# Block differences of the adjacency on VectorE instead of GpSimd, and a reordered head, in a gated graph network kernel

**Profiler page.** How to read it: one execution, slowest core, us unless ns; L and a number is a source line. 1 busy time by engine, 2 the same in 40 slices (tenths; PEclk the granted TensorE clock), 3 DMA queues, 4 the chain that set the end, 5 groups by cost and what they waited for, 6 DMA issues and landing times.

```text
span 1210.3 us, 13668 instructions
## 1 busy us (share of the span) xinstructions
PE 1110.3 (92%) x5749; PEld 553.4 (46%) x5749; DVE 651.3 (54%) x949; ACT 353.3 (29%) x521; POOL 175.0 (14%) x73
## 2 busy tenths in 40 slices
PE   2885396899999999999999999999999999999997
PEld 2752142344544444544444454444445444444466
DVE  5759858721761571474265267237327625614777
ACT  3570121210322332232222233223223223222354
POOL 0019669124000000200000010000020000001200
PEclk8877598899999999999999999999999999999998
DMA  8370000000000000000000000000000000003001
GB/s 304 140 279 1 0 1 1 1 1 1 1 1 1 1 1 1 1 1 1 1 1 1 1 1 1 1 1 1 1 1 1 1 1 1 1 1 110 1 1 71
DMA packets 9917, 28.02 MB, mean 23 GB/s; under 512 B 2304, under 2 KB 3968, under 8 KB 7808
## 3 DMA queue, kind: packets, MB, share of 16 engines
q1 hardware_dynamic: 9856, 27.14, 6.1%
HBM read 25.04 MB, written 2.10 MB: 22 GB/s over the span
## 4 chain that ended last, share of the span: by engine, by line
PE 64%; DVE 27%; ACT 7%; issue 1%; DMA 1%; SPq 0%; DVEq 0%; ACTq 0%
PE psum L1291 31%; PE psum L1309 20%; PE psum L1224 7%; DVE psum L916 4%; DVE psum L915 4%; DVE work L905 3%; DVE work L840 3%; ACT psum L534 3%; DVE state_t L934 2%; DVE Lp L947 2%; ACT work L534 1%; DVE work L927 1%; DVE psum L922 1%; ACT work L541 1%; DVE psum L941 1%; DVE state_t L942 1%
## 5 line engine op out<-in xcount | busy, mean ns | idle before, releaser
L1309 PE MATMUL psum<-work,W 128*128 128x512 f16 x2160 | 474.5, 381 | 17.4 <-DVE work L905 17.4
L1309 PEld LDWEIGHTS psum<-work,W 128*128 128x128 f16 x2160 | 212.3, 98 | 270.2 <-issue 22.2
L1291 PE MATMUL psum<-Xu,Lp 128*128 128x512 fp8e4 x896 | 202.4, 386 | 0.0
L1291 PE MATMUL psum<-Xv,Lp 128*128 128x512 fp8e4 x896 | 197.3, 379 | 0.0
L1291 PEld LDWEIGHTS psum<-Xu,Lp 128*128 128x128 f16 x896 | 89.1, 99 | 106.8 <-issue 6.7
L1291 PEld LDWEIGHTS psum<-Xv,Lp 128*128 128x128 f16 x896 | 87.8, 98 | 103.9
L534 ACT ACTIVATE psum<-psum,gate_b,inv 128x512 f32<-128x512 f32 x80 | 60.1, 751 | 243.6 <-DVE psum L916 243.6
L389 POOL TENSOR_TENSOR work<-work 128x512 f32<-128x512 f32 x16 | 20.2, 1264 | 752.5 <-ACT work L480 752.5
L915 DVE SCALAR_TENSOR_TENSOR psum<-work,c_gate,psum 128x512 f32<-128x512 f16 x120 | 89.7, 748 | 25.7 <-PE psum L1309 25.7
L916 DVE SCALAR_TENSOR_TENSOR psum<-work,c_gate,psum 128x512 f32<-128x512 f16 x120 | 90.7, 756 | 4.2
L888 DVE TENSOR_TENSOR work<-psum,work 128x512 f32<-128x512 f32 x16 | 11.1, 691 | 138.6 <-PE psum L1291 138.6
(11 more groups left out here) (164 smaller groups left out, 931.6 us busy)
## 6 DMA issues: line engine op xcount, KB each, us to landing
work<-adj_dram SPq DMA_DIRECT2D x16, 1024.0 KB, 8.1
Xv<-x_dram SPq DMA_DIRECT2D x8, 512.0 KB, 8.3
out_dram<-Xv SPq DMA_DIRECT2D x8, 256.0 KB, 2.1
Xu<-L_gnn_r_W_dram SPq DMA_DIRECT2D x1, 768.0 KB, 4.5
Xu<-L_gnn_z_W_dram SPq DMA_DIRECT2D x1, 768.0 KB, 6.0
Xu<-L_gnn_h_W_dram SPq DMA_DIRECT2D x1, 768.0 KB, 7.4
Xv<-L_gnn_o_W_dram SPq DMA_DIRECT2D x2, 256.0 KB, 3.5
Xu<-L_gnn_in_W_dram SPq DMA_DIRECT2D x1, 256.0 KB, 7.7
```

The source lines that it names most:

```text
L1291: last = mm(bank[SET_BANKS[d][b]], Lp[:, part, piece, i, :], moving(d, p, right, i), start=(fresh and i == 0 and part == HI), stop=(i == H ...
L1309: last = mm(b, W16[:, wp, q, k, m * P:(m + 1) * P], src, start=(first and i == 0 and j == 0), stop=(final and i == len(kts) - 1 and j == 2))
```

**Starting point.**

- time, median of 3 runs: 1211.13 us (1209.31 to 1211.81)
- profiled execution: 1212.04 us, span 1210.3 us
- TensorE busy: 1110.3 us (92%)
- VectorE busy: 651.3 us (54%)
- ScalarE busy: 353.3 us (29%)
- GpSimd busy: 175.0 us (14%)
- mean granted TensorE clock: 0.954

**Reference program.**

```python
h = relu(layernorm(x))
state = h
for _ in range(5):
    s_in, s_out = state @ in_W.T + in_b, state @ out_W.T + out_b
    a_in, a_out = A @ s_in, A.T @ s_out
    a = concat([a_in, a_out, state])
    r, z = sigmoid(a @ r_W.T + r_b), sigmoid(a @ z_W.T + z_b)
    h_hat = tanh(concat([a_in, a_out, r * state]) @ h_W.T + h_b)
    state = (1 - z) * state + z * h_hat
x = x + (tanh(state @ o1_W.T + o1_b) @ o2_W.T + o2_b)
h = relu(layernorm(x))
s = A @ h[:, 0]                       # 0 where a row of A is empty
out = x + relu(h @ w_self.T + s[:, None] * sum(w_neigh, axis=1)[None, :])
```

**Patch.**

- The block differences leave GpSimd. VectorE takes them as 64 operations of a quarter piece each (`build`): 20 between the splits of groups 4 to 7, 4 in chunks 0 and 1, 40 between the splits of groups 8 to 15. GpSimd takes `diag_row` from VectorE instead.
- The head: x is loaded before the weights; the scales `sigma` are one per gate, applied when the combined weights are taken from PSUM rather than before turning; ScalarE normalises three of four chunks of x; the order of the adjacency rows changes, and the sums of groups 0 to 3 begin after four tiles (32/3 matmuls per tile) where groups 0 to 2 began after eight. Group 4 is now the one that stands on both sides of the degree maximum.
- At the start of steps 1 to 4 TensorE turns pieces 9 and 10 after the products P5 and P2.

```diff
-GROUPS0 = [(p, d, q, f) for p in range(2) for d in range(2) for q in (1, 0) for f in range(FT)]
-GROUP0_BANKS = [0, 1, 2, 4, 0, 1, 2, 3, 0, 1, 2, 3, 0, 1, 2, 3]
-ROWS = [h * HALF + t for t in range(HALF) for h in range(2)]
+GROUPS0 = [(p, d, q, f) for p in range(2) for d in range(2) for q in ((0, 1) if p + d == 0 else (1, 0))
+           for f in range(FT)]
+GROUP0_BANKS = [0, 1, 2, 4, 7, 0, 1, 2, 0, 1, 2, 3, 0, 1, 2, 3]
+ROWS = [0, 1, 2, 3, 8, 9, 10, 11, 4, 5, 6, 7, 12, 13, 14, 15]
...
         def _(sp):
-            for q, src in enumerate((r_W, z_W, h_W)):
...
+            for c in range(CHUNKS):
+                for b in range(2):
+                    sp.dma_start(xs[:, 4 * c + 2 * b:4 * c + 2 * b + 2, :], rows_of(x, c)[:, b]).then_inc(x_loaded[c], 16)
             for s, src in enumerate((in_W, out_W)):
                 sp.dma_start(inw[:, s, :, :], src.rearrange("(k p) d -> p k d", p=P)).then_inc(in_w_loaded, 16)
+            for q, src in enumerate((r_W, z_W, h_W)):
+                sp.dma_start(wst[q], src.rearrange("(m p) k -> p m k", p=P)).then_inc(gate_w_loaded[q], 16)
...
@@ GpSimd
-            pool.wait_ge(adj_cast, TILES)
-            differences(1, 0)
-            pool.wait_ge(adj_t_ready, TILES)
-            differences(0, 0)
-            last_difference(0, 0)
-            last_difference(1, 0)
-            differences(0, 1)
-            differences(1, 1)
-            last_difference(0, 1)
-            last_difference(1, 1)
+            pool.wait_ge(ident16_ready, 1)
+            pool.wait_ge(c_ready, 1)
+            for i in range(TILES):
+                diag_row(i)
...
@@ ScalarE, head
-            for u in range(UNITS):
-                scale_unit(u)
-            for u in range(UNITS):
-                take_unit(u)
+            take_turned(0)
+            take_turned(1)
+            first_norm(1)
+            take_turned(2)
+            first_norm(2)
+            first_norm(3)
+            combined(0)
+            combined(1)
             cast(0)
...
@@ VectorE
+            def build(count):
+                for d, p, k, i in BUILD[built[0]:built[0] + count]:
+                    piece = [x_piece(d, p, j)[:, 2 * i:2 * i + 2, :] for j in range(7)]
+                    if k == T1:
+
+                        if i == 0:
+                            dve.wait_ge(sum0_done, 4 if p + d == 0 else 8 * p + 4 * d + 2)
+                        ins = nc.vector.tensor_tensor(piece[T1], piece[X12], piece[X11], ALU.subtract, saturate=False)
+                        if i == 3:
+                            ins.then_inc(x_built, 1)
+                        continue
+                    if k == T3:
+                        ins = nc.vector.tensor_tensor(piece[T3], piece[X22], piece[X12], ALU.subtract, saturate=False)
...
                         keep_part(K, n - 2)
+                        if K < 2:
+                            build(1)
...
             split_state(0)
+            dve.wait_ge(adj_cast, TILES)
+            dve.wait_ge(x_turned, 2 * CHUNKS)
+            dve.wait_ge(own_w_split, 3)
             for g in range(4, 8):
+                build(5)
                 split_uv0(g)
             dve.wait_ge(deg_ready, 2 * CHUNKS)
             chunk(0)
             chunk(1)
             for g in range(8, 16):
+                build(5)
                 split_uv0(g)
...
@@ TensorE
+            for i in range(4, TILES):
                 turn_adj(i)
-                sum_columns(i - 2)
-                for k in range(12 * (i - 8), 12 * (i - 7), 4):
-                    group0(k // 32, k % 32, k % 32 + 4)
...
+                to = 32 * (i - 3) // 3
+                for k in range(summed, to):
+                    if k == 64:
+                        pe.wait_ge(adj_t_ready, 8)
+                    group0(k // 32, k % 32, k % 32 + 1)
...
             pe.wait_ge(adj_t_ready, TILES)
-            group0(3, 0, 16)
+            group0(4, 0, 16)
             pe.wait_ge(deg_top_ready, 1)
             mm(bank[5][:, 0:P], ones16[:, :], top_diag16, start=True, stop=True).then_inc(deg_top_spread, 1)
-            group0(3, 16, 32)
+            group0(4, 16, 32)
             pe.wait_ge(u_scale_ready, 1)
             for i in range(2):
                 spread_degrees(i)
-            whole_group0(4)
+            whole_group0(5)
             for i in range(2, 5):
                 spread_degrees(i)
-            whole_group0(5)
+            whole_group0(6)
             for i in range(5, 2 * CHUNKS):
                 spread_degrees(i)
-            whole_group0(6)
             whole_group0(7)
             chunk(0)
...
             for t in range(1, STEPS):
                 product(t, 0, 0, "P1", FRONT)
+                product(t, 0, 0, "P5", FRONT)
+                product(t, 0, 0, "P2", ALL)
                 turn_left(t - 1, 9)
-                product(t, 0, 0, "P5", FRONT)
                 turn_left(t - 1, 10)
-                product(t, 0, 0, "P2", ALL)
```

More of the change, by code:

```diff
@@ L98, in gnn_kernel @@
         ones32 = sb("ones32", [P, P], F32)
[L99 to L102, removed]
+        wmax = sb("wmax", [P, 4], F32)
+        wtop = sb("wtop", [P, 5], F32)
+        wbound = sb("wbound", [P, 4], F32)
+        sigma = sb("sigma", [P, 3], F32)
         c_gate = sb("c_gate", [P, UNITS, 2], F32)
         gate_b = sb("gate_b", [P, UNITS], F32)
-        inv = sb("inv", [P, UNITS], F32)
+        inv = sb("inv", [P, 3], F32)
         o1b = sb("o1b", [P, FT], F32)
@@ L138, in gnn_kernel @@
             "p (c t k n) -> p c t k n", c=2, t=HALF, k=7)
[L140 to L147, removed]
+        xs = Xv[:, :, :, :, :].rearrange("p c t k n -> p (c t) (k n)")[:, :, 4 * CHUNK:4 * CHUNK + 4 * D].bitcast(F32)
+        w_area = [Xu[:, p, 4:7, :].rearrange("p k n -> p (k n)").bitcast(F32) for p in range(2)]
+        wst = [w_area[0][:, 0:6 * D], w_area[0][:, 6 * D:12 * D], w_area[1][:, 0:6 * D]]
+        wst = [w.rearrange("p (m k) -> p m k", m=FT) for w in wst]
+        inw = w_area[1][:, 6 * D:10 * D].rearrange("p (s k n) -> p s k n", s=2, k=FT)
         top_diag16 = Lp[:, LO, S4, 0, :]
@@ L359, in _, with diag_row @@
             nc.gpsimd.tensor_copy(ident16[:, :], ident[:, :]).then_inc(ident16_ready, 1)
[L361 to L371, removed]
+            def diag_row(i):
+                it = ROWS[i]
+                pos = PER_CHUNK * ORDER.index(it // PER_CHUNK) + it % PER_CHUNK
+                pool.wait_ge(adj_cast, i + 1)
+                nc.gpsimd.tensor_scalar(deg[:, 0, tile_cols(0, it // 2, it % 2)], ident16[:, :],
+                                        deg_col[:, pos:pos + 1], None, ALU.mult).then_inc(diag_in, 1)
             def combine_state(t):
@@ new lines, in combined, with own_weights @@
+            def combined(q):
+                b = COMBINED_BANKS[q]
+                act.wait_ge(w_combined, q + 1)
+                act.wait_ge(sigma_ready, 1)
+                nc.scalar.activation(W16[:, HI, q, 0:4, :].rearrange("p k n -> p (k n)"),
+                                     psum[:, b:b + 2, :].rearrange("p b n -> p (b n)"), ACT.Copy,
+                                     scale=sigma[:, q:q + 1]).then_inc(wc_hi, 1)
+            def own_weights(q):
+                act.wait_ge(own_w_turned, q + 1)
+                act.wait_ge(sigma_ready, 1)
+                nc.scalar.activation(W16[:, HI, q, 4:6, :].rearrange("p k n -> p (k n)"), bank[OWN_W_BANKS[q]],
+                                     ACT.Copy, scale=sigma[:, q:q + 1]).then_inc(own_w_hi, 1)
@@ L457, in first_left, with first_norm @@
+            def first_norm(c):
+                act.wait_ge(norms_ready, 1)
+                for j in range(4 * c, 4 * c + 4):
+                    ins = nc.scalar.activation(xs[:, j, :], xs[:, j, :], ACT.Relu, bias=shift0[:, j:j + 1],
+                                               scale=rstd[:, j:j + 1])
+                ins.then_inc(h0_scaled, 1)
             def first_left(i):
                 f, h, piece = FIRST_LEFT[i]
-                act.wait_ge(h0_ready, CHUNKS)
+                act.wait_ge(h0_ready, 1)
+                act.wait_ge(h0_scaled, 2 * h + 1)
@@ L597, in chunk @@
                 switch_on(K, 5)
-            for u in range(UNITS):
-                scale_unit(u)
-            for u in range(UNITS):
-                take_unit(u)
+            take_turned(0)
[6 more added lines that the diff above has]
+            combined(1)
             cast(0)
-            for i in range(2):
-                combined(i)
+            first_left(0)
+            first_left(1)
             cast(1)
-            for i in range(2, 4):
-                combined(i)
+            first_left(2)
+            first_left(3)
             cast(2)
+            combined(2)
             cast(3)
[L611 to L615, removed]
+            for q in range(3):
+                own_weights(q)
             for i in range(4, TILES):
@@ L736, in power_of_two @@
                                              ALU.mult, ALU.add))
[L739 to L749, removed]
             def stats_of(c):
```

(196 more changed lines are left out.)

175 lines of the change are left out of this document (65 added, 110 removed).

**Estimate beforehand.** TensorE was taken to bound the kernel except in its first quarter, where the change acts. Sum: 1211 - 30 - 7 - 8 - 3 - 17 + 17 = 1163 us, stated as 1164, range 1147 to 1181.

**Effect.** New time over old: 0.9524, so faster.

The changed kernel takes 1152.89 us (median of 4 runs, 1152.13 to 1153.7); the kernel before took 1210.41 us beside it. The ratio is 0.9524, 95% interval 0.9508 to 0.9541: 57.5 us less. The span of the profiled execution is 1151.8 us (1210.3 before), and the mean granted clock 0.984 (0.954 before). The forecast was 1164 us, range 1147 to 1181.

A forecast was written before the change was run, and what follows sets the result against it.

The forecast's parts named there:

- The main cause: Before the scales and first chunks: GpSimd's differences stretch VectorE's operations; moving them removes TensorE's 30.4 us wait and saves 17.4 us.
- The clock: Around the long wait for the degree maximum: 3 us saved by a clock that no long idle has lowered.
- The new work on VectorE: 64 differences at 1.22 us, 77 us: 8 to 10 us new idle before chunk 0, 5 more in chunks 0 and 1.
- Second half: Second half of the sums: 2 to 4 us new idle, as forty differences (49 us) nearly fill eight groups (55 us).
- the head: While adjacency arrives: one more group done, 7 us; earlier sums, x first and fewer weight copies save some 8 us.
- the step end: Turning pieces 9 and 10 later at the start of steps 1 to 4 moves the time by a microsecond at most.

**Why the prediction was right on the time and wrong in two terms.**

The prediction was 1164 us, the measured time 1152.9 us. It named the right main cause. Its sum of gains missed one term of 16 us and held another that is nearly empty; that it came within 11 us is in part luck, since these two errors cancel.

**The main cause, as predicted: GpSimd's block differences held VectorE.** The prediction took TensorE's wait of 30.4 us for the degree maximum, and most of the 17.4 us between the first chunks, for the effect of GpSimd operations of 7.5 us on VectorE. With the differences alone moved to VectorE, and all else as before, the kernel took 1170.5 us against 1210.2 us: 39.6 of the 57.3 us between the kernel before and the changed kernel. VectorE's comparison of two maxima took 0.16 us where it had taken 6.91 us. With them alone moved back out of the changed kernel, it took 1180.9 us, 28.0 us more, and VectorE's operations again ended with GpSimd's. The two amounts differ mostly in chunks 0 and 1, where the kernel before waited 15.8 us between the chunks and this one 5.5 us; the part does not have one worth for all surroundings. The prediction put this part at 33 us, 6.6 us too little: it left out that an earlier wait of 3.7 us, for a copy that stood behind a stretched diagonal row (6.45 us in place of 0.28 us), and the slow matmuls behind it, 2.3 us, have the same cause and go with it.

Of the Trainium skill this is the page "SBUF — State Buffer", section "Who interferes with whom": GpSimd shares one port pair with VectorE, the one that comes first holds it for its whole instruction, and a VectorE instruction with two SBUF inputs, or in a two-port mode (which copies and `tensor_scalar` can enter), has to wait, while one with a single SBUF input outside these modes does not. The traces here agree: with the differences moved back to GpSimd, the state update with both inputs in SBUF took 4.18 us instead of 0.69, and a `tensor_scalar` of 128x128 f16 7.42 instead of 0.25, while the gate bias, whose other input is PSUM, kept its 0.76 us. Four `tensor_scalar` of a single column ran at 0.15 us each beside a difference, as without one: not every `tensor_scalar` is held.

**The clock, as predicted.** The prediction allowed 3 us for a clock not lowered by the long idle. In the kernel before, the half group ahead of the wait took 5.92 us and the one behind it 6.50 us; in the changed kernel both take 3.6 us at a granted clock of 1.00. Behind the long wait that is 2.9 us, the 3 us of the prediction; the 2.3 us ahead of it (granted clock 0.61) belong to the earlier wait of 3.7 us.

**The new work on VectorE, as predicted.** The price of 1.22 us per difference was right. The prediction set 8 to 10 us of new idle before chunk 0 and 5 us in the chunks; the waits measured are 2.2 + 4.8 before and within chunk 0's first gate and 1.1 + 1.1 + 5.0 us behind it, 14.2 us in all against 13 to 15. Not in the prediction: the clock fell behind these waits, and TensorE's busy time in the two chunks was 3.3 us longer than without them. That the waits came from the order of VectorE's work and not from its amount is shown: with 12 of the 20 differences put into VectorE's wait of 15.5 us for the degrees, the waits fell to 2.7 us and the time to 1140.4 us, 12.5 us less.

**Second half: right size, wrong cause.** The prediction charged 2 to 4 us because forty differences nearly fill eight groups of sums. The cost was 6 us: a wait of 4.2 us and a lower clock behind it. Most of it is the very effect that the change removes elsewhere: GpSimd's four combinations of the state ran beside five of VectorE's differences, which took 10.1 us instead of 5.8. With the combinations held back until the splits were done, the wait went and the kernel took 1148.8 us, 4.1 us less.

**First step that failed: the head.** The prediction counted 7 us for one group more among the adjacency tiles and 8 us for a fuller TensorE there, from an idle of 3.8 us and a clock of 0.54 between 60 and 75 us. With the differences on VectorE and the old order at the step starts, the kernel with the new head took 1169.2 us and the one with the old head 1170.5 us: 1.3 us, not 15, and that is within the spread of the runs (1167.6 to 1170.6 us for the first). The move of the diagonal rows to GpSimd is in this number too; it was not tried by itself. Two things took the 15 us. The loop over the tiles ends at 99.9 us instead of 100.2 us, so the 8 us were used up by the extra group and never saved as time: they and the 7 us are the same gain counted twice. Over the first 100 us TensorE waited 25.6 us instead of 27.9 us, and was busy for 74.4 us instead of 72.0 us with the extra group of some 7 us in it, at a mean granted clock of 0.93 instead of 0.85: less idle and a faster clock paid for the group, and nothing was left over. And that group was done before a wait for VectorE: TensorE reached chunk 0 at 132.9 us instead of 136.3 us with the old head, and began the second half at 195.1 us instead of 194.8 us, because VectorE's splits for the chunks stood in its list behind 20 differences, and these behind a state split that waited 15.5 us. With 12 of the 20 moved ahead of that split, the new head was worth 3.2 us: 5.3 us at chunk 0, of which waits for VectorE in chunks 0 and 1 took 2.7 us again.

**Second step that failed: the step end.** The prediction said that turning pieces 9 and 10 later moves the time by a microsecond at most; its only ground was that TensorE is the limit everywhere but in the first quarter. It is 16.3 us: the changed kernel with the old order at the start of the steps took 1169.2 us. The rows were there to be read in the kernel before (TensorE's waits from 270 to 1000 us):

```profile
PE psum L1388 <- DVE work L957: 8.1, 4, 2.0
PE psum L1388 <- DVE state_t L942: 2.0, 4, 0.5
```

That is 10.1 us, 2.5 us in each of four steps, and the clock falls after them: in steps 2 to 4 the 16 matmuls behind the stop took 5.30 us instead of 3.62 us (granted clock 0.68 instead of 1.00), 1.7 us each time. In 30 us slices a stop of 2.5 us still shows as a 9 for busy and a 9 for the clock, and the rows of waits that the prediction used end at 330 us.

The two wrong terms have opposite signs: 13.7 us too much in the head, 16.3 us too little at the steps, which the sum left out. The differences brought 39.6 us net of their own cost, and the prediction had 33 us (30 + 3, with 17 saved and 17 given back), 6.6 us too little. Together that is 9.2 of the 11.1 us by which the forecast was too high; 1 us is the rounding up to 1164, and the rest a kernel before that measured 0.8 us less beside the experiments.

**What to carry to other kernels.**

Where small VectorE operations on a chain last as long as the GpSimd operation beside them, the price of the GpSimd work is the chain, not GpSimd's idle: moving it to VectorE was worth 39.6 us though it added some 79 us of work there, and then the moved work belongs in VectorE's own waits (12.5 us more) and away from the GpSimd work that is left (4.1 us). A gain in an early stage counts only up to the next point where another engine sets the time: a group of 6.8 us done earlier was worth 1.3 us, no more than the runs differ. Look for short waits that recur in each step over the whole span before calling an engine full: four stops of 2.5 us with their clock were 16.3 us.

**What the runs showed of the hardware that was not expected.**

- The collision costs both sides when both have short operations: four GpSimd combinations took 2.20 us each instead of 1.27, and five VectorE differences beside them 10.1 us instead of 5.8.
- On fp8 data the same subtraction of 4096 columns takes GpSimd 7.47 us and VectorE 4.62 us in four pieces.
- A short stop can lower the clock: with a wait of 0.5 us and one of 2.0 us within 4 us, the next 16 matmuls took 5.30 us instead of 3.62 us in three of four steps of the kernel before; in the first, behind the same two waits, they took 3.62 us. With the differences alone on VectorE a single wait of 1.96 us ahead of step 1's 16 matmuls, TensorE's only wait since chunk 2, was followed by a granted clock of 0.71, and they took 5.10 us. What tells the cases apart was not tried.
